# Scatters and gathers issued pair by pair, the value product one pair later

### What is the reference?

```python
xn = layernorm(x)
# attention: 16 heads of 8, rotary embedding on q and k
q, k, v = rope(xn @ Wq.T + bq), rope(xn @ Wk.T + bk), xn @ Wv.T + bv
scores = where(causal, -max, einsum('bhqd,bhkd->bhqk', q, k) / sqrt(8))
attn = einsum('bhqk,bhkd->bhqd', softmax(scores), v) @ Wo.T + bo
# experts: top 2 of 8 for each of 4096 tokens, 128 -> 512 -> 128, exact gelu
gate = softmax(xn @ gate_w)
s, idx = top_k(gate, 2); s = s / s.sum(-1)
h = gelu(einsum('td,edf->etf', xn, w1) + b1)
y = einsum('etf,efd->etd', h, w2) + b2
out = x + attn + s[0] * y[idx[0], t] + s[1] * y[idx[1], t]
```

### What does the change do?

GpSimd issues one scatter behind the selects of each of the first five pairs, or one gather behind those of pairs 1 to 4, where it issued them all behind the period's selects and the rotary products. VectorE adds one gathered tile behind each of the first four pairs' maxima, where it added four at the period's end; `add_out`, which adds the attention output to the same `acc`, waits for one addition more. TensorE's three parts of the value product follow the scores of pairs 1, 2, 3 instead of 0, 1, 2. ScalarE takes the exponentials of pair 3 ahead of the copy of the value product out of PSUM (`evac_o`). `SCATTERS` is 5, `GATHERS` 4, `PAIRS` 6.

```diff
         @block.gpsimd  (step)
                     for u in range(PAIRS):
                         ...
                                 last.then_inc(masked, 1)
+                        if b.n < EXPERTS_AT:
+                            if period == 0 and u == 0:
+                                pool.wait_ge(places_ready, 1)
+                                pool.wait_ge(slots_cleared, 16 * (BLOCKS // CLEAR))
+                            if u < SCATTERS and SCATTERS * period + u < 2 * NT:
+                                scatter(SCATTERS * period + u)
+                        elif 1 <= u <= GATHERS:
+                            gather(GATHERS * (period - NI * EXPERTS_AT) + u - 1)
                     if i < 2 and b.n + 2 < NB:
                         rope_qk(b.plus(2), i)
-                    if b.n < EXPERTS_AT:
-                        if period == 0:
-                            pool.wait_ge(places_ready, 1)
-                            pool.wait_ge(slots_cleared, 16 * (BLOCKS // CLEAR))
-                        for n in range(SCATTERS * period, min(SCATTERS * (period + 1), 2 * NT)):
-                            scatter(n)
-                    else:
-                        for n in range(GATHERS):
-                            gather(GATHERS * (period - NI * EXPERTS_AT) + n)
         @block.scalar  (step)
                     exps(b, i, 2)
+                    exps(b, i, 3)
                     if i > 0 or b.n > 0:
                         evac_o(b if i else b.plus(-1), (i - 1) % NI)
                     ...
-                    exps(b, i, 3)
         @block.vector  (add_out)
-                wait(dve, results_added, GATHERS * (NI * (b.n + 1 - EXPERTS_AT) + 2) if key_b else 2 * NT)
+                wait(dve, results_added, GATHERS * (NI * (b.n + 1 - EXPERTS_AT) + 3) if key_b else 2 * NT)
         @block.vector  (step)
                             split_qk(b.plus(2), i - 1)
+                        period = NI * (b.n - EXPERTS_AT) + i - 1
+                        if period >= 0 and pair < GATHERS:
+                            add_expert(GATHERS * period + pair)
                         if pair == 3 and i == 3 and b.n > 0:
                             add_out(b.plus(-1), b)
-
-                    period = NI * (b.n - EXPERTS_AT) + i - 1
-                    if period >= 0:
-                        for n in range(GATHERS * period, GATHERS * (period + 1)):
-                            add_expert(n)
         @block.tensor  (step)
-                        if pair < 3 and weighs:
-                            weigh(prev, (i - 1) % NI, ((0,), (1,), (2, 3))[pair])
+                        if 1 <= pair < 4 and weighs:
+                            weigh(prev, (i - 1) % NI, ((0,), (1,), (2, 3))[pair - 1])
```

### What did one profiled run look like?

One profiled execution on the slowest core, in us unless ns is written; L12 is line 12 of the kernel. 1 busy time (PEld: TensorE's weight loads), 2 busy tenths in 40 slices (PEclk: granted clock), 3 DMA queues, 4 the chain that ended last, 5 costly groups with the idle time before them and its releaser, 6 DMA issues.

```text
span 645.2 us, 13013 instructions
## 1 busy us (share of the span) xinstructions
PE 523.8 (81%) x4132; PEld 310.1 (48%) x4132; DVE 442.3 (69%) x863; ACT 327.1 (51%) x829; POOL 309.9 (48%) x475
## 2 busy tenths in 40 slices
PE   2658679699779879875999999999878778888893
PEld 1323223233334333335999999995334334334342
DVE  7988886658747667862566666665798888886221
ACT  1301026447536546643666666666645555656640
POOL 5392146968867878820000000001775775766842
PEclk9858558879979889987999999999979989999757
DMA  7184400231231142463222222220013104201105
GB/s 207 34 233 147 112 5 15 59 101 42 59 91 50 37 111 59 164 216 98 58 67 69 65 66 68 65 66 24 18 47 102 41 21 103 68 24 35 33 17 146
DMA packets 57793, 49.10 MB, mean 76 GB/s; under 512 B 8464, under 2 KB 46864, under 8 KB 57616
## 3 DMA queue, kind: packets, MB, share of 16 engines
q1 hardware_dynamic: 50272, 34.10, 19.4%
q0 software_dynamic: 4096, 8.40, 4.6%
q10 hardware_dynamic: 3376, 5.97, 2.7%
HBM read 17.51 MB, written 16.25 MB: 52 GB/s over the span
## 4 chain that ended last, share of the span: by engine, by line
PE 42%; DVE 20%; POOL 18%; issue 8%; DMA 4%; ACT 3%; SPq 3%; DVEq 1%; POOLq 0%; ACTq 0%
PE st L1310 10%; POOL xg_dram L596 7%; DVE nm L860 6%; PE po L1173 6%; PE st L1136 6%; PE po L1319 5%; PE wk L1157 4%; PE st L1319 4%; DVE acc L1062 3%; POOL probs L622 3%; POOL probs L617 2%; DVE part L860 2%; SPq L431 2%; DMA m_dram<-mrow 2%; PE st L1193 2%
## 5 line engine op out<-in xcount | busy, mean ns | idle before, releaser
L713 ACT ACTIVATE probs<-st 128x384 f32<-128x384 f32 (+1 forms) x384 | 180.9, 524 | 157.8 <-PE st L1136 152.2
L617 POOL TENSOR_SCALAR_AFFINE_SELECT probs<-probs 128x256 f32<-128x256 f32 x128 | 51.7, 421 | 188.5 <-ACT probs L713 188.2
L1136 PE MATMUL st<-stack 32*128 32x512 f32 (+3 forms) x512 | 100.2, 426 | 38.8 <-ACT probs L713 19.2
L860 DVE TENSOR_REDUCE nm<-wk 128x2 f32<-128x1024 f32 (+1 forms) x97 | 108.1, 1130 | 18.4 <-PE wk L1157 17.9
L1147 PE MATMUL wk<-stack 32*128 32x512 f32 (+3 forms) x512 | 98.5, 423 | 20.4 <-DVE nm L860 14.9
L1173 PE MATMUL po<-probs,v 128*32 128x512 f32 (+3 forms) x1024 | 100.7, 494 | 13.5 <-POOL probs L617 13.3
L753 ACT ACTIVATE scratch<-st,scratch 128x128 f32<-128x128 f32 x288 | 82.1, 368 | 48.2 <-PE st L1310 47.0
L1136 PEld LDWEIGHTS st<-stack 32*128 32x128 f32 x512 | 48.2, 199 | 112.9 <-issue 55.4
L1157 PE MATMUL wk<-maskb,identb 128*128 128x256 bf16 (+1 forms) x384 | 92.0, 326 | 0.0
L1310 PE MATMUL st<-scratch 128*128 128x128 f32 x576 | 82.0, 287 | 2.2 <-DVE scratch L1024 1.6
L1310 PEld LDWEIGHTS st<-scratch 128*128 128x128 f32 x576 | 72.5, 198 | 5.6 <-DVE scratch L1024 4.1
(11 more groups left out here) (113 smaller groups left out, 676.0 us busy)
## 6 DMA issues: line engine op xcount, KB each, us to landing
stack<-halves SPq DMA_DIRECT2D x64, 128.0 KB
xg_dram<-probs SPq DMA_DIRECT2D x12, 384.0 KB, 4.7
xg<-xg_dram SPq DMA_DIRECT2D x72, 64.0 KB, 1.8
y_dram<-scratch SPq DMA_DIRECT2D x72, 64.0 KB, 1.6
stack<-halves SPq DMA_DIRECT2D x64, 64.0 KB
xn_room<-in_w_dram ACTq DMA_DIRECT2D x1, 2064.0 KB, 8.8
acc<-in_x_dram SPq DMA_DIRECT2D x8, 256.0 KB, 6.0
stack<-zeros SPq DMA_DIRECT2D x32, 64.0 KB
```

What stands on the lines that cost most here:

```text
L617: nc.gpsimd.affine_select(out=v, in_=v, pattern=pat, compare_op=ALU.is_ge, fill=0.0, base=0, channel_multiplier=-1).then_inc(masked, 1)
L713: nc.scalar.activation(probs[i % 2][:, 2 * gp + h, at:at + w], st[:, n % ST_BANKS, 0:w], ACT.Exp, scale=SCALE).then_inc(st_free, 1)
L860: nc.vector.tensor_reduce(dst, src, AX.X, ALU.max, negate=True).then_inc(wk_free[w], 1)
L1136: last = nc.tensor.matmul(st[:, (n + h) % ST_BANKS, col:col + width], k[r, i, kt * P:kt * P + P], q[r, i, kt * P:S], start=True, stop=True ...
```

### How fast was the old version?

| what | before |
|---|---|
| median of three runs | 647.46 us |
| span of the profiled execution | 645.2 us |
| mean granted TensorE clock | 0.885 |
| busy, of the span: TensorE / VectorE / ScalarE / GpSimd | 81% / 69% / 51% / 48% |
| GpSimd busy in 107 to 262 us (scatters) | 120.8 of 155 us |
| 480 to 560 us (gathers): TensorE, VectorE, GpSimd busy | 65.3, 68.7, 52.1 of 80 us |
| the experts' stage, 330 to 450 us: TensorE busy | 118.0 of 120 us |
| scatter (L596), 64 of them, mean | 0.991 us |
| gather (L603), 64 of them, mean | 0.958 us |
| addition of a gathered tile (L1062), 64 of them, mean | 0.524 us |
| pair's maxima (L860, 1024 elements), mean | 1.130 us |

### Faster or slower?

The kernel now needs 2.8% less time.

| | before | changed |
|---|---|---|
| median | 645.06 us (641.49 to 654.04, 4 runs) | 628.07 us (626.78 to 629.89, 4 runs) |
| ratio | | 0.972, 95% interval 0.966 to 0.978 |
| span of the profiled execution | 645.2 us | 626.7 us (its own time 628.45 us) |
| mean granted TensorE clock of it | 0.885 | 0.894 |
| GpSimd: idle just before the 64 scatters / 64 gathers | 17.6 / 20.8 us | 11.1 / 10.2 us |

The change is 17.0 us faster by the medians. Executions of one and the same kernel spread by up to 3.4% with the clock that they are granted (the kernel before: 632.4 to 653.8 us in 19 executions, mean clock 0.903 down to 0.858), and the stated ratios are taken from each kernel's fastest executions, so that beside a kernel before with many executions they come out higher than the medians do; both are given.

The account below looks back on a forecast made before the run. The prediction took TensorE to carry most of the path, stopping where GpSimd or VectorE hand it something late. Its terms summed as 647.5 - 8 - 4 - 2 = 633.5 us, with a range from 619 to 647.

Parts of the forecast that it names:

- 8 in the scatter half: Scatter half, 107 to 262 us: one scatter behind each pair's selects and a later product remove most product waits; 8 us.
- 4 in the gather half: Gather half: one addition per pair hides perhaps a third of the 14.3 us that score matmuls wait for VectorE's maxima; 4 us.
- 2 at the end: Kernel's end: last four gathers issued ahead of the last selects, so the chain goes through the value product instead; 2 us.
- the later product helps: Scatter half: giving the product one pair more, with scatters spread, removes most of its 25.6 us idle; within the 8 us.
- The way to a slower kernel: GpSimd's selects: waits for additions, scatters or gathers delay the product about 0.4 us more in 32 periods; about 660 us; slower 0.06.
- the additions far longer beside a gather: Gather half: the four additions in one block take 0.52 us each on average, far longer when run beside a gather.

### Why was the prediction right in the time, and where its terms were off?

The prediction was 633.5 us from 647.5, a gain of 14 us made of 8 in the scatter half, 4 in the gather half and 2 at the end. Measured were 628.07 us against 645.06, a gain of 17 us; in the two profiled executions (18.5 us apart) it was made of 12.7, 1.0 and 5.9 us, with 1.1 us lost elsewhere. The scatter half is here the stretch from ScalarE's first exponential to the experts' first weights, the gather half that from the last expert output to the last exponential, and the end or tail what follows. TensorE's idle time in a stretch is its length less TensorE's matmul busy time.

**The main cause is GpSimd's block of scatters, and the prediction named it.** GpSimd took its instructions in program order. Five scatters of 0.96 us with 0.30 us between them, behind 4 us of rotary products in two periods of four, kept it from the next period's selects for up to 10.2 us (167.13 to 177.35 us), and TensorE's value product waited behind them. The profile showed it on the chain (rotary product from 169.68, scatters to 177.35, selects, product at 179.25 us). With one scatter behind each pair's selects that half takes 188.3 us in place of 201.0. Putting only the scatters back into a block takes it back to 197.9 us and the kernel to 635.8 us. Spreading the scatters in the kernel before (and the last four gathers, which brought nothing there) gives 187.6 us in that half and 633.7 us in all, where the kernel before takes 645.6 beside it.

Most of the gain lies in the periods with the long block, and part of it stands at a higher clock. From one of VectorE's normalisations to the next, two of these periods took 16.4 and 16.2 us and now take 11.9 and 10.8 us, 9.9 us less; TensorE's idle time in them fell by 5.4 us, and the rest goes with a granted clock of 0.58 and 0.79 before against 0.71 and 1.00 after. Before and after, columns: stretch, length, busy time of TensorE matmul, TensorE weight load, VectorE, ScalarE, GpSimd (instructions), granted clock, DMA share, GB/s:

```profile
123.80:140.16 16.36, 13.06 (x83) 4.46 (x84) 7.51 (x13) 6.26 (x13) 12.35 (x22) 0.58 0.44 117
174.38:190.58 16.20, 11.85 (x91) 5.02 (x91) 8.13 (x13) 6.15 (x13) 12.36 (x22) 0.79 0.44 118
```

```profile
124.39:136.29 11.90, 10.99 (x83) 3.88 (x83) 7.54 (x13) 6.15 (x13) 10.62 (x17) 0.71 0.40 111
170.99:181.76 10.77, 9.41 (x91) 4.30 (x91) 8.23 (x14) 6.26 (x13) 9.64 (x16) 1.00 0.43 117
```

**The term of 8 us, where 12.7 came, started from a sum that counts one wait twice.** The prediction added 14.1 us of waits of the weight load and 11.5 us of waits of the matmul to 25.6 us. Both are the same six waits of the product for selects, as TensorE loads weights beside its matmuls; one of them in both views of the kernel before:

```profile
179.25 0.20 PEld L1173 LDWEIGHTS po<-probs,v 128*32 128x32 f32 x8 [3.17 <-POOL probs L617]
179.25 1.93 PE L1173 MATMUL po<-probs,v 128*32 128x512 f32 x8 [2.79 <-POOL probs L617]
```

So no more than 12.2 us of the product's waits could go in the whole half, and all of them went. TensorE's idle time in it fell by 9.8 us (34.7 to 24.9), close to the 8 us; the other 2.9 us are matmul busy time (166.3 to 163.4 us), at a granted clock of 0.93 against 0.90. That the wrong start still gave a fair term is luck: it was cut down because GpSimd's busy time and its gaps between scatters (138 of 155 us) left less than 17 us before GpSimd would bound the half. It never did. From the first scatter to the end of the last, the kernel before had 16.5 us of 155.7 free on GpSimd, and the changed kernel has 12.6 of 148.3, as the gaps ahead of the 64 scatters shrank from 17.6 to 11.1 us once selects stood between them (0.17 us ahead of a scatter instead of 0.30).

**That the later product helps was wrong for the kernel as a whole.** The prediction counted it with the scatters as room for the selects, and there it does help where the scatters stand in a block: alone in the kernel before it shortens the scatter half from 201.0 to 193.0 us, though at a granted clock of 0.96 against 0.90, and TensorE's idle time in it falls by only 1.9 us (34.7 to 32.8). But in the gather half that idle time grows from 31.5 to 35.8 us, and the kernel gets 6.3 us slower (651.9 against 645.6 us). Where the scatters are spread it is not needed: taken back out of the changed kernel it leaves the scatter half as it is (187.7 against 188.3 us). The trace shows where its cost stands. The first part of the product used to run just ahead of the matmul that turns VectorE's maxima; now that matmul follows a pair's score matmuls directly and waits for exponentials and for the maxima, 7.8 us in the gather half instead of 0.6 us. With the additions spread this costs less than it does beside their blocks: TensorE is idle 25.9 us with the early product and 25.4 to 27.2 with the late one. Why the blocks of additions make it dearer was not tested by itself.

**Spreading gathers and additions did what was said to TensorE's waits, and the time did not show it.** 4 us were expected of it. The waits for maxima fell from 14.3 to 2.3 us, with 3.8 us of new ones, and TensorE's idle time in the gather half from 31.5 to 25.4 us. In the changed kernel's profile the matmuls then took 5.1 us longer (154.7 to 159.8 us of busy time), at a granted clock of 0.88 against 0.90, and the stretch shrank by 1.0 us only. Nearly the same work, without its last four gathers, took 177.9 us at 0.94 in another execution, so one profile cannot size this term. The runs can: with gathers and additions put back in blocks, the changed kernel takes 647.4 us, 19 us more by the medians; of the 17.5 us between the two profiled executions 5.9 are the tail and 10.4 a gather half of 195.6 us with TensorE idle for 36.0 us. Beside the late product the spread is worth about 10 us of idle time; beside the early product (31.5 or 31.6 against 25.9 us) it is worth about 6. Within the change it thus pays for the late product first. Put together as medians over the kernel before beside each: spreading the scatters (with the last four gathers) gives 0.982, spreading the other gathers and the additions too, with the product still early, 0.967, and the later product on top 0.974. So the second largest part of the gain, tail included, is that of the gathers and additions, and the later product gives a part back, as far as different series can be compared.

**The tail gave 5.9 us, not 2.** The prediction took 2 us for the end, where it saw that the last gather, its landing of 2.51 us and its addition hold back the last normalisation. From the last exponential to that normalisation the time fell from 8.2 us (627.9 to 636.09) to 4.2 us (615.3 to 619.48). The prediction left out what the wait does to the clock: TensorE stood idle for 4.5 us, to 636.6 us, and its last 12 transposes and products then ran at a granted clock of 0.50, the lower level of 1.2 GHz, in 3.19 us; in the changed kernel it pauses for 0.7 us ahead of them, the granted clock is 1.00, that is 2.4 GHz, and they take 1.81 us. The changed kernel with just the last four gathers put back behind the last selects shows it again: its tail is 17.2 us, and the last transposes and products take 1.13 and 2.09 us, as in the kernel before, where they take 0.67 and 1.17 us in the changed kernel. All four kernels with the last gathers behind the last selects show this pause (4.5 to 5.0 us) and these times; the three with all gathers spread pause for 0.7 us and take 0.67 us for the transposes, though in one of them, the one with the scatters in a block, the last products still took 2.09 us. The Trainium skill, "TensorE: Matmul & The Clock Gate", Part 1, describes such a gate with the two levels 1.2 and 2.4 GHz that follows how busy TensorE has been; the trace agrees, with a granted clock of 0.50 behind the 4.5 us without a matmul.

**The way to a slower kernel did not come.** The fear was that GpSimd would wait amid its selects for VectorE's additions, and that a scatter or gather ahead of each select would hold up the product. In the changed kernel the gathers wait 1.0 us in all for additions (7.4 us before), and the product's matmuls do not wait for selects. A gather ahead of a select can still cost: with only the scatters and the last period's four gathers spread, and the gathers of the period before left in a block, that block and the four gathers together held up the last selects, the product waited 3.65 us for them, and the tail stayed at 18.1 us.

**One reason given was wrong:** the prediction had the additions far longer beside a gather. In the kernel before, four of them took 1.71 us with a gather beside them and 4.46 us beside three rotary products.

What stays open: how much of the gather half's length is the change and how much the clock of one execution, and whether the early product with everything else of the change is truly faster (623.2 us in 4 runs, in another series than the changed kernel's 628.1, with overlapping intervals). Whether the change itself raised the granted clock in the scatter half stays open too: two of the kernels with the scatters in a block had 0.90 and 0.91 there, the third 0.96, those with the scatters spread 0.92 to 0.94.

### What carries over to other kernels?

A block of small in-order jobs that nobody waits for yet still delays whoever waits for the engine behind it; put one job behind each piece of the urgent work, and look first at the period where two such blocks meet. When parts of a change act on each other, as the late product and the blocks of additions do here, undo each alone and do each alone, since the sum may hide one that costs. Do not add the waits of TensorE's weight loads to those of its matmuls: they can be one wait seen twice. Compare the idle time of the engine that sets the pace beside the length, because with a changing clock one execution's length can hide a gain of several microseconds; and read the last few microseconds by themselves, where a wait is paid once in full and again in clock.

### What did the runs show of the hardware?

VectorE's addition of a gathered tile has both its large inputs in SBUF, and beside GpSimd's rotary products, which have too, it takes far longer: the block of four at 520.67 us took 4.46 us, the one at 534.81 us, with a gather beside it from 535.42 us, 1.71 us. Timelines of the kernel before, VectorE and then GpSimd:

```profile
520.67 4.46 DVE L1062 SCALAR_TENSOR_TENSOR acc<-yg,share,acc 128x128 f32<-128x128 f32 x4
...
534.81 1.71 DVE L1062 SCALAR_TENSOR_TENSOR acc<-yg,share,acc 128x128 f32<-128x128 f32 x4
```

```profile
520.63 1.27 POOL L545 TENSOR_TENSOR scratch<-scratch,rope_sb 128x512 f32<-128x512 f32 x1
521.87 1.32 POOL L546 TENSOR_TENSOR scratch<-scratch,rope_sb 128x512 f32<-128x512 f32 x1
523.27 1.26 POOL L548 TENSOR_TENSOR scratch<-scratch 128x512 f32<-128x512 f32 x1
...
535.42 1.00 POOL L603 DMA_INDIRECT yg<-y_dram,place  x1 [0.62 <-DVE acc L1062]
```

The chain there gives the additions 1.31, 1.20 and 1.24 us, about one rotary product each (1.26 to 1.32 us): the two engines take turns. The Trainium skill, "SBUF — State Buffer", section "SBUF: two separate sides", has it as a port pair that a VectorE instruction with two SBUF inputs and a GpSimd instruction reading SBUF hold in turn for a whole instruction; this trace agrees. In the changed kernel the additions come earlier in the period than the rotary products, their mean falls from 0.524 to 0.405 us, and other small VectorE instructions meet the rotary products instead: at 509.13 us the 128x4 step of the maxima took 1.31 us, and 0.15 us at 521.84 us.

GpSimd's next indirect DMA starts 0.30 us behind the one before it, but 0.15 to 0.17 us behind the end of a select, so a select between two scatters costs less than its 0.41 us.
